# Totals of the softmax row sums: from GpSimd to VectorE, in an attention and feed-forward layer

**Profile.** The page is one execution under the profiler, slowest core; times in us unless marked ns, Lnnn a source line. Parts: engine busy times, 40 slices in busy tenths (PEclk is TensorE's granted clock), DMA queues, the critical chain, the costliest instruction groups (busy, mean ns, idle before and its releaser), DMA issues.

```text
span 1331.5 us, 18464 instructions
## 1 busy us (share of the span) xinstructions
PE 1093.4 (82%) x5920; PEld 559.2 (42%) x5920; DVE 1011.9 (76%) x1725; ACT 626.2 (47%) x1723; POOL 663.0 (50%) x801
## 2 busy tenths in 40 slices
PE   0676699998796899978796999889798889886997
PEld 0333344444443344434452444444454444442554
DVE  5578697877757888857766997968599999982655
ACT  1664245544545455534554545545475545440322
POOL 2564366455745566534745566446586645550000
PEclk9789899998998999989998999999999999997999
DMA  5677799897937899877938998988679999994000
GB/s 140 138 149 147 141 187 186 149 165 134 181 62 114 157 166 179 166 140 127 182 53 130 173 190 159 177 148 161 117 116 164 184 183 188 180 184 89 24 17 32
DMA packets 694863, 189.12 MB, mean 142 GB/s; under 512 B 680304, under 2 KB 691952, under 8 KB 694768
## 3 DMA queue, kind: packets, MB, share of 16 engines
q1 hardware_dynamic: 692864, 187.69, 77.6%
q10 hardware_dynamic: 1904, 0.27, 0.1%
HBM read 13.31 MB, written 4.47 MB: 13 GB/s over the span
## 4 chain that ended last, share of the span: by engine, by line
PE 21%; DVE 15%; DMA 12%; POOL 9%; issue 7%; ACT 2%; SPq 2%; POOLq 0%; DVEq 0%; ACTq 0%
DMA pT<-p 9%; DVE p L1041 5%; DVE neg_max L1015 5%; PE pair L1240 5%; POOL p L743 4%; PE outT L1146 2%; PE outT L1147 2%; PE outT L1148 2%; PE pair L1146 2%; POOL total L729 2%; PE pair L1147 2%; PE pair L1148 2%; DMA spread_w<-w_max 1%; SPq L624 1%; POOL q_root L715 1%
## 5 line engine op out<-in xcount | busy, mean ns | idle before, releaser
L847 ACT ACTIVATE e<-pair,bias,q_scale 128x1024 f32<-128x1024 f32 (+7 forms) x384 | 367.2, 961 | 334.8 <-DVE bias L1025 251.3
L1240 PE MATMUL pair<-kT,qT 128*128 128x512 f16 (+3 forms) x1920 | 427.4, 356 | 79.4 <-ACT e L847 60.4
L743 POOL TENSOR_SCALAR p<-e,inv 128x128 f16<-128x128 f32 (+15 forms) x256 | 322.7, 1262 | 178.6 <-DMA pT<-p 99.2
L1015 DVE TENSOR_REDUCE neg_max<-pair 128x1 f32<-128x1024 f32 (+7 forms) x384 | 343.2, 904 | 66.4 <-PE pair L1240 64.4
L1041 DVE SCALAR_TENSOR_TENSOR p<-e,inv,p 128x128 f16<-128x128 f32 (+15 forms) x256 | 362.8, 1426 | 22.2 <-POOL p L743 22.0
L1240 PEld LDWEIGHTS pair<-kT,qT 128*128 128x128 f16 x1920 | 173.0, 100 | 268.5 <-ACT e L847 97.7
L1146 PE MATMUL outT<-pT,v 128*128 128x512 f16 x544 | 211.5, 389 | 54.2 <-DMA pT<-p 52.3
L1147 PE MATMUL outT<-pT,v 128*128 128x512 f16 x544 | 211.7, 389 | 0.0
L1148 PE MATMUL outT<-pT,v 128*128 128x512 f16 x544 | 211.0, 388 | 0.0
L729 POOL TENSOR_SCALAR total<-sums 128x1 f32<-128x1 f32 x128 | 85.8, 670 | 178.3 <-ACT e L847 173.7
L1146 PE MATMUL misc<-w,out 128*128 128x256 f16 x256 | 73.6, 287 | 40.5 <-DVE out L1047 39.2
(11 more groups left out here) (143 smaller groups left out, 1474.1 us busy)
## 6 DMA issues: line engine op xcount, KB each, us to landing
pT<-p SPq DMA_TRANSPOSE x256, 5.1
kept_ff<-pT SPq DMA_DIRECT2D x6, 384.0 KB, 3.1
x<-in_L_attn_x_dram SPq DMA_DIRECT2D x4, 512.0 KB, 8.8
out_dram<-x SPq DMA_DIRECT2D x16, 128.0 KB, 1.8
w_raw<-in_L_attn_Wq_dram SPq DMA_DIRECT2D x3, 512.0 KB, 4.7
w_raw<-in_L_attn_Wo_dram SPq DMA_DIRECT2D x3, 512.0 KB, 4.4
qT<-q SPq DMA_TRANSPOSE x64, 3.4
w<-kept_ff SPq DMA_DIRECT2D x1, 768.0 KB, 5.6
```

The lines of the kernel that those rows point to most:

```text
L743: nc.gpsimd.tensor_scalar(p16[:, at:at + n], src, inv[:, b % SMALL:b % SMALL + 1], 1.0, ALU.mult, ALU.mult).then_inc(p_hi, 1)
L847: nc.scalar.activation(e[:, at + start:at + start + width], pair_bank[bank][:, 0:width], ACT.Exp, bias=bias[:, a:a + 1], scale=q_scale[:, ...
L1015: nc.vector.tensor_reduce(neg_max[:, b % SMALL, s:s + 1], pair_bank[bank][:, 0:width], AX.X, ALU.max, negate=True).then_inc(max_done, 1)
L1240: last = nc.tensor.matmul(pair_bank[bank][:, a:a + w], qT[:, u % QRING, GH * q_part + h, :], keys, start=(q_part, k_part) == (0, 0), stop= ...
```

**Starting point.**

| | value |
|---|---|
| median of 3 runs | 1334.34 us (1330.6 to 1336.88) |
| profiled execution, its span | 1333.64 us, 1331.5 us |
| TensorE busy | 1093.4 us, 82% |
| VectorE busy | 1011.9 us, 76% |
| GpSimd busy | 663.0 us, 50% |
| ScalarE busy | 626.2 us, 47% |
| main DMA queue, share of 16 engines | 77.6% |

**Task.**

```python
x = x + attn(_layernorm(x), Wq, Wk, Wv, Wo, gq, gk)
x = x + ffn(_layernorm(x), gate_w, up_w, down_w, gate_s, up_s, down_s)

# attn
q = rms_norm((x @ Wq).reshape(B, S, 16, 128), gq)
k = rms_norm((x @ Wk).reshape(B, S, 4, 128), gk)
v = (x @ Wv).reshape(B, S, 4, 128)
attn = jnp.einsum('bqhd,bkhd->bhqk', q, k) * 128 ** -0.5
attn = jax.nn.softmax(jnp.where(causal, attn, -jnp.inf), axis=-1)
return jnp.einsum('bhqk,bkhd->bqhd', attn, v).reshape(B, S, 2048) @ Wo
```

**Change tried.** The step that adds and scales the sums of a head is issued on VectorE instead of GpSimd, with the same operands and the same waits. The plan gives it a cost of 0.2 in place of 0.35, and the scheduler lays out the orders of all engines anew.

```diff
@@ -248,7 +248,7 @@
                     [("bias", b), ("lo", E_SPOT[b][1]) if E_SPOT[b][1] is not None else None, late("inverse", b, SMALL),
                      ("exp", b, s - 1) if s else ("exp", b - 1, len(score_slots((b - 1) // GH)) - 1) if b else None])
             add("dve", ("bias", b), 0.2, -1, [("max", b, s) for s in range(len(slots))] + [("q_scale", u)], 0.16)
-            add("pool", ("total", b), 0.35, 0, [("exp", b, len(slots) - 1), late("inverse", b, SMALL), late("total", b, 1)])
+            add("dve", ("total", b), 0.2, 0, [("exp", b, len(slots) - 1), late("inverse", b, SMALL), late("total", b, 1)])
             add("dve", ("inverse", b), 0.15, 0, [("total", b), late("lo", b, SMALL), late("inverse", b, 1)])
             add("pool", ("hi", b), 0.4 + 0.00085 * n * P, 1, [("inverse", b), late("hi", b, 1),
                                                             ("turn", P_SPOT[b][1]) if P_SPOT[b][1] is not None else None])
@@ -717,20 +717,6 @@
                     pool.wait_ge(gains_ready, 1)
                     nc.gpsimd.tensor_scalar(q_scale[:, a, :], q_root[:, a, :], c_gain[:, 0:1], 1.0,
                                             ALU.mult, ALU.mult).then_inc(q_scaled, 1)
-                elif kind == "total":
-                    b = step[1]
-                    u, h, a = b // GH, b % GH, b % SMALL
-                    final = len(score_slots(u)) - 1
-                    bank, count = plan.pair_of(("score", b, final))
-                    pool.wait_ge(pair_free[bank], count)
-                    if b >= SMALL:
-                        pool.wait_ge(inv_done, b - SMALL + 1)
-                    if final:
-                        nc.gpsimd.tensor_scalar(total[:, a:a + 1], sums[:, a, 0:1], sums[:, a, 1:2], 2.0 ** -14,
-                                                ALU.add, ALU.mult).then_inc(total_done, 1)
-                    else:
-                        nc.gpsimd.tensor_scalar(total[:, a:a + 1], sums[:, a, 0:1], 2.0 ** -14, 1.0,
-                                                ALU.mult, ALU.mult).then_inc(total_done, 1)
                 elif kind == "hi":
                     b = step[1]
                     n = unit_tiles(b // GH) * P
@@ -1026,6 +1012,20 @@
                                                 ALU.min, ALU.mult).then_inc(bias_done, 1)
                     else:
                         nc.vector.tensor_scalar(bias[:, a:a + 1], neg_max[:, a, 0:1], scale, None, ALU.mult).then_inc(bias_done, 1)
+                elif kind == "total":
+                    b = step[1]
+                    u, h, a = b // GH, b % GH, b % SMALL
+                    final = len(score_slots(u)) - 1
+                    bank, count = plan.pair_of(("score", b, final))
+                    dve.wait_ge(pair_free[bank], count)
+                    if b >= SMALL:
+                        dve.wait_ge(inv_done, b - SMALL + 1)
+                    if final:
+                        nc.vector.tensor_scalar(total[:, a:a + 1], sums[:, a, 0:1], sums[:, a, 1:2], 2.0 ** -14,
+                                                ALU.add, ALU.mult).then_inc(total_done, 1)
+                    else:
+                        nc.vector.tensor_scalar(total[:, a:a + 1], sums[:, a, 0:1], 2.0 ** -14, 1.0,
+                                                ALU.mult, ALU.mult).then_inc(total_done, 1)
                 elif kind == "inverse":
                     b = step[1]
                     a = b % SMALL
```

**Outcome.** Change in run time: +0.54%.

| | before | after |
|---|---|---|
| median of 9 runs each | 1335.42 us | 1342.96 us |
| lowest to highest | 1330.6 to 1342.07 us | 1339.54 to 1345.14 us |
| profiled execution, its span | 1333.64 us, 1331.5 us | 1345.14 us, 1343.3 us |

The ratio is 1.0054, with a 95% interval from 1.0034 to 1.0075. The kernel became slower by about 7 us, clear of the noise.

A forecast was written before the change was run, and what follows sets the result against it. No one engine was taken to bound the attention stage, a chain crossing engines for each head. A 13 us gain against 9 + 6 us lost on VectorE gave about +2 us: 1336 us predicted, range 1316 to 1357 us.

The forecast's parts named there:

- The net of the move: Whole kernel: half the chain gain against VectorE's added work; about +2 us, a wash.
- 27 us of totals on the chain: Two-sum totals on GpSimd: their 2% of the chain that ended last, some 27 us of 1331.5, at most, comes off.
- 9 + 6 us: VectorE's added 60 us: 9 us back at its 15% share of the chain, some 6 us more from the wide blocks.
- The added VectorE work: 256 small totals on VectorE: about 60 us more busy time, from 1012 to about 1071 us.
- The bias steps: VectorE's own steps of the same shapes, used as price: 128 x 268 ns + 128 x 208 ns, about 60 us.
- that idle time (36.6 us): VectorE in front of the reciprocal, idle until totals on GpSimd ended: 25.3 + 11.3 us; part was expected to stay.
- The halved gain: Two-sum totals (mean 670 ns against 286 ns) would queue behind long VectorE work, so half of 27 us, 13 us, was taken.
- the newly laid order scatters it either way: Orders of the engines' queues, laid anew: said to scatter the +2 us net either way; no size given.
- Slower by over 0.5%: Outcome for the whole kernel, chance 0.38; faster by over 0.5% had 0.35, within 0.5% 0.27.
- The strongest slower way: VectorE becomes the bound and pays 60 us less the 36.6 us idle: about 24 us more, 1358 us.

**Why the time came out as it did, and where the prediction was right or wrong.**

The main cause is the new order of the queues, and not the move of the totals. With the totals on VectorE and every other step left in its old place the kernel took 1329.38 us, against 1329.41 us for the kernel before on the same chip (ratio 0.9997, interval 0.9980 to 1.0014). With the totals left on GpSimd and the queues in the new order, which was laid for totals on VectorE, it took 1369.08 us (ratio 1.0291). The change as made, both together, came to 1342.96 against 1335.42 us, 1.0054.

- **The net of the move, forecast as a wash of +2 us, was a wash.** Up to 27 us of totals on the chain, halved to 13 us, were to be gained, and 9 + 6 us to be lost to VectorE's added work. In the old orders the move gave 0.0 us, with an interval of -2.7 to +1.9 us. Only this net was measured and neither term by itself, so that two terms of 13 and 15 us nearly cancelled, as they should, is partly luck.
- **The added VectorE work was over-sized.** The bias steps gave 60 us. The totals measured 205 and 145 ns where the bias steps take 268 and 208 ns, so 45 us in all. In the old orders the engine's busy time grew by 27.8 us, and that cost no time: 26.2 us of idle time in front of totals and reciprocals went away in exchange. In the new orders it grew by 42.6 us, but there the low halves, which were not changed, took 15.6 us longer. The forecast saw that idle time (36.6 us) but used it only in its slower case.
- **The halved gain had the right reason.** The two-sum totals averaged 670 ns on GpSimd, read as time lost beside long VectorE work. In the trace before, 54 of the 128 took over 0.5 us, and 53 of these ended 0.13 to 0.14 us after a low half on VectorE did. A total queued on VectorE behind that low half must wait for it as well. How much of the 27 us this took was not measured.
- **The step that failed is the last one, "the newly laid order scatters it either way".** It was given no size, so the sum put it at nothing, and it was the whole result: the new order cost 0.54%, about 7 us, where the move itself cost 0.0 us. The centre of 1336 us stood 7 us low for that. The range (1316 to 1357 us) was wide enough to hold the time. Slower by over 0.5%, which is what came, had the largest chance, 0.38, but it came by a narrow margin (the interval is 0.34 to 0.75%), and no step of the sum led there.
- **The strongest slower way, VectorE becoming the bound at 1358 us, did not happen.** The same VectorE work in the old orders cost nothing.

Where in the new order the loss sits is only partly known. It looks spread: new orders in the last of four groups alone cost 0.18% (interval 0.0 to 0.36%), in the first three alone 0.26% (0.03 to 0.48%), but single profiles give the last group 4 to 8 us, where 0.18% is 2.4 us. It is not the maximum that was laid between a total and its reciprocal: with the reciprocal right behind its total for 229 of 256 heads the ratio was 1.0108. At the start of each group the new order also puts the low fp16 halves of some probabilities behind the maxima of eight more heads. Moving eight of them up at each of three group starts gave 1.0146, but their transposes stayed late, so that run leaves open what the late low halves cost.

Two things, at least, set the kernels under new orders apart in their traces. One is that the high halves of the probabilities on GpSimd and the low halves on VectorE run at the same time more often, 85 to 90 us in the four profiles under new orders throughout against 50 and 55 us under old ones (68 and 74 us with new orders in one part), and last longer: the low halves 375.1 to 378.4 us against 362.8 (before) and 359.8 us (the move alone in the old orders), the high halves 335.0 to 346.7 against 322.7 and 325.3 us. The other is waits of the one queue that issues the transposes, in front of a query (L607) and for an earlier unit's product with V (L616). Before the change, in SyncE's waits:

```profile
SPq L616 <- PE outT L1148: 37.0, 17, 6.6
SPq L607 <- DVE q L1008: 35.4, 21, 4.6
```

After it:

```profile
SPq L607 <- DVE q L994: 56.8, 23, 11.8
SPq L616 <- PE outT L1148: 52.8, 20, 8.6
```

The wait for the low half of the queries was 56.8 to 69.5 us in the four profiles under new orders throughout, and 40.5 us with the move alone in the old ones. At the start of the last group such a wait holds the transposes of the probabilities behind it: with the low halves moved up, the first of them began 14.7 us earlier than in the changed kernel, and its transpose still went out at 983.75 us, where it was 983.72 us, behind a query for which the queue waited 15.7 us. In the changed kernel, where both the low half and its transpose are late, the second block of 128 rows in the last group ends 22.9 us later than before, and part of that is made up by the end. How much of the 7 us each of the two makes was not tried and stays open: no single engine's new order can be mixed with the old ones of the others, as each wants the others' (the queues would wait on each other in a ring).

**What to carry to other kernels.**

When a change to one step makes a scheduler lay out all queues anew, there are two changes. Time them apart, by inserting the step into the old orders by hand, before judging the step; here the order moved the time by 0.5%, and the step, in the old orders, by nothing. Work moved to a busy engine can be free where that engine had waited for this very work, so set the idle time that the move removes against the busy time that it adds.

**What the runs showed of the hardware that was not expected.**

**What the engine of a small step is worth depends on the order around it.** Moving 256 totals from GpSimd to VectorE was worth 0.0% in the old orders and 2.3% in the new ones (1.0291 to 1.0054), which were laid for totals on VectorE.

**A small instruction on VectorE holds it for less than its own duration.** After the change a total of 0.20 us at 1062.54 let an independent maximum start at 1062.66, 0.12 us later; that is also the median of the 88 such pairs with a total of two sums. In front of a reader of its result, with the move alone in the old orders, the step is 0.24 us, and between 0.23 and 0.25 us for all 128 totals of two sums:

```profile
1041.31 0.21 DVE L1027 TENSOR_SCALAR total<-sums 128x1 f32<-128x1 f32 x1
1041.55 0.17 DVE L1038 RECIPROCAL inv<-total 128x1 f32<-128x1 f32 x1
```

**A tiny GpSimd instruction can last as long as VectorE's current one.** From the timelines of GpSimd and of VectorE, before the change:

```profile
1051.24 1.61 POOL L729 TENSOR_SCALAR total<-sums 128x1 f32<-128x1 f32 x1
```

```profile
1051.17 1.54 DVE L1041 SCALAR_TENSOR_TENSOR p<-e,inv,p 128x1280 f16<-128x1280 f32 x1
1052.88 0.16 DVE L1035 RECIPROCAL inv<-total 128x1 f32<-128x1 f32 x1 [0.17 <-POOL total L729]
```

The total began 0.07 us after the low half and ended 0.13 us after it; undisturbed ones of two sums take 0.27 us. The Trainium skill, in "SBUF — State Buffer", section "SBUF: two separate sides", describes a port pair of VectorE and GpSimd as an exclusive lock, held for a whole instruction by whichever took it first, and names VectorE instructions with two inputs in SBUF among those that take it against a GpSimd instruction that reads SBUF. The trace agrees: the low half reads two tensors in SBUF, and 53 of the 54 totals of two sums that took over 0.5 us end 0.13 to 0.14 us behind one.
